# Third feed-forward gate beside the first two, the second feed-forward product near the head of the next TensorE slot, and the residual one slot sooner

### What is the reference?

```python
def shift_tokens(t):                      # second half of the features comes from the token before
    a, s = jnp.split(t, 2, -1)
    s = jnp.pad(s, ((0, 0), (1, 0), (0, 0)))[:, :-1]
    return jnp.concatenate([a, s], -1)

def attn_layer(x, Wqkv, qs, ksc, Wo):      # 16 heads of 64
    ...
    q = l2norm(q) * qs
    k = l2norm(k) * ksc
    ...                                    # rotary tables on q and k
    out = local_attention(q, k, v)         # windows of 32, each sees itself and the one before
    return out.transpose(0, 2, 1, 3).reshape(b, n, INNER) @ Wo

def ffn_layer(x, g, bln, W1, b1, W2, b2):
    mu = x.mean(-1, keepdims=True)
    var = ((x - mu) ** 2).mean(-1, keepdims=True)
    xn = (x - mu) / jnp.sqrt(var + 1e-05) * g + bln
    hg = xn @ W1 + b1                      # 128 -> 2 * 341
    a, gate = jnp.split(hg, 2, -1)
    return a * jax.nn.gelu(gate, approximate=False) @ W2 + b2

for i in range(DEPTH):                     # 6 layers
    x = attn_layer(shift_tokens(x), Wqkv[i], q_scale[i], k_scale[i], Wo[i]) + x
    x = ffn_layer(shift_tokens(x), ln_g[i], ln_b[i], W1[i], b1[i], W2[i], b2[i]) + x
...
x = x + _layernorm(linear_attention(_layernorm(x)))   # the first block, ahead of the layers
x = x + _layernorm(six_layers(_layernorm(x)))
```

### Which lines change?

On VectorE, the third gate of a chunk follows the first two at the chunk's step 3, where it stood at step 4 ahead of the rotation, and the residual stands at step 4, where it stood at step 5. On TensorE, the down product stays in step 4, and stands after the transposes of probabilities and ahead of the output transposes, where it stood after the transposes of q and k. Everything else keeps its place.

```diff
--- before.py
+++ after.py
@@ -686,8 +686,6 @@
                     normalize_out(u)
                 if (u := unit(n, MAX_LAG)) is not None:
                     subtract_max(u)
-                if (f := chunk(n, 4)) is not None:
-                    gated(f, 2)
                 if (f := chunk(n, 1)) is not None:
                     stats(f)
                 if result(n, "stats") == 0:
@@ -701,7 +699,8 @@
                 if (f := chunk(n, 3)) is not None:
                     gated(f, 0)
                     gated(f, 1)
-                if (f := chunk(n, 5)) is not None:
+                    gated(f, 2)
+                if (f := chunk(n, 4)) is not None:
                     residual(f)
                     if f % NCH == 0 and f // NCH < DEPTH - 1:
                         dve.wait_ge(x_ready, f + 1)
@@ -1197,6 +1196,8 @@
                     transpose_probs(u, n)
                 if (f := chunk(n, 3)) is not None:
                     up(f, 2)
+                if (f := chunk(n, 4)) is not None:
+                    down(f)
                 if (u := unit(n, OT_LAG)) is not None:
                     transpose_out(u, n)
                 free_scores(n)
@@ -1212,8 +1213,6 @@
                     project(u)
                 if (u := unit(n, QT_LAG)) is not None:
                     transpose_qk(u, n)
-                if (f := chunk(n, 4)) is not None:
-                    down(f)
                 if (f := chunk(n, 2)) is not None:
                     up(f, 0)
                     up(f, 1)
```

### What does the profiler show before the change?

How to read it: one execution, slowest core, us unless ns; L and a number is a source line. 1 busy time by engine, 2 the same in 40 slices (tenths; PEclk the granted TensorE clock), 3 DMA queues, 4 the chain that set the end, 5 groups by cost and what they waited for, 6 DMA issues and landing times.

```text
span 655.6 us, 30501 instructions; the slowest of 8 cores (647.4 to 655.6 us)
## 1 busy us (share of the span) xinstructions
PE 570.0 (87%) x12120; PEld 453.4 (69%) x12120; DVE 544.6 (83%) x1589; ACT 397.5 (61%) x1088; POOL 470.5 (72%) x482
## 2 busy tenths in 40 slices
PE   5747689999999999889999999999998999999963
PEld 4525567777777777667777777777786777787752
DVE  3688788998898989789999888989988988988634
ACT  1315557667667667466667758567757575847541
POOL 1339978787878877868787978787978786878401
PEclk8767999999999999899999999999998999999986
DMA  6525566554665545655444454344354344334300
GB/s 182 154 75 92 116 133 132 113 100 116 103 129 125 116 98 115 84 124 139 108 101 113 119 133 114 104 111 117 89 126 107 85 95 92 86 82 94 94 2 20
DMA packets 67003, 69.51 MB, mean 106 GB/s; under 512 B 5424, under 2 KB 46640, under 8 KB 66864
## 3 DMA queue, kind: packets, MB, share of 16 engines
q1 hardware_dynamic: 66864, 67.56, 45.4%
HBM read 51.11 MB, written 16.44 MB: 103 GB/s over the span
## 4 chain that ended last, share of the span: by engine, by line
PE 58%; DVE 19%; issue 11%; POOL 1%; ACT 1%; DVEq 0%; POOLq 0%; ACTq 0%
PE bank L1025 10%; PE bank L1186 9%; PE bank L1055 6%; PE bank L1149 6%; PE bank L1161 5%; PE bank L1172 5%; PE bank L1120 5%; PE bank L1102 4%; PE bank L1142 3%; DVE rot_memory L653 3%; DVE sumsq L667 2%; PE bank L1111 2%; DVE o_sb L634 2%; PE bank L1076 1%; DVE scores L619 1%
## 5 line engine op out<-in xcount | busy, mean ns | idle before, releaser
L767 POOL TENSOR_TENSOR rnorm<-floored,half_neg 128x8 f32<-128x8 f32 x120 | 196.9, 1641 | 82.2 <-DVE floored L672 81.6
L894 ACT ACTIVATE square<-bank 128x512 f32<-128x512 f32 x120 | 71.1, 593 | 167.5 <-PE bank L1025 167.5
L785 POOL TENSOR_TENSOR rot_memory<-rot_memory,rnorm 128x512 f32<-128x512 f32 x120 | 125.2, 1044 | 13.8
L1025 PE MATMUL bank<-wqk_hi,xw 128*128 128x512 f32 x240 | 110.0, 459 | 12.1 <-DVE rot_memory L662 4.2
L653 DVE TENSOR_TENSOR rot_memory<-bank,tables 128x512 f32<-128x512 f32 x120 | 82.2, 685 | 15.7 <-ACT square L894 11.5
L776 POOL TENSOR_TENSOR rot_memory<-rot_memory 128x256 f32<-128x256 f32 x120 | 87.6, 730 | 0.0
L1149 PE MATMUL bank<-k_sb,q_sb 64*32 64x64 f32 x3840 | 83.6, 238 | 0.7 <-issue 0.7
L667 DVE TENSOR_REDUCE sumsq<-square 128x8 f32<-128x512 f32 x120 | 81.1, 676 | 0.0
L1172 PE MATMUL bank<-ident,o_sb 128*128 128x128 f32 x240 | 48.8, 285 | 37.1 <-DVE o_sb L634 22.3
L1120 PE MATMUL bank<-ident,rot_memory 128*128 128x128 f32 x480 | 73.7, 277 | 1.2 <-POOL rot_memory L785 1.2
L1102 PE MATMUL bank<-wv,X 128*128 128x256 f32 x240 | 73.5, 389 | 0.0
(11 more groups left out here) (115 smaller groups left out, 1256.9 us busy)
## 6 DMA issues: line engine op xcount, KB each, us to landing
vs_memory<-v_by_token SPq DMA_DIRECT2D x120, 260.0 KB, 4.3
v_by_token<-raw SPq DMA_DIRECT2D x240, 65.0 KB
wqk<-in_Wqk SPq DMA_DIRECT2D x24, 256.0 KB, 5.2
wv<-in_Wv SPq DMA_DIRECT2D x6, 512.0 KB, 6.5
wo<-in_Wo SPq DMA_DIRECT2D x6, 512.0 KB, 6.1
w<-in_W SPq DMA_DIRECT2D x6, 341.0 KB, 4.8
w<-in_W SPq DMA_DIRECT2D x6, 192.0 KB, 3.9
scales<-in_qk_scale SPq DMA_DIRECT2D x6, 128.0 KB, 6.8
```

The costliest lines, as they stand in the source:

```text
L767: pool.tensor_tensor(rnorm[:, u % NORM_RING, :], floored[:, r], half_neg[:, 0:2 * QH], ALU.pow).then_inc(rnorm_done, 1)
L785: pool.tensor_tensor(rot[:, r, 0], rot[:, r, 0], rnorm[:, u % NORM_RING, :, None].broadcast_to([P, 2 * QH, DH]), ALU.mult).then_inc(scaled ...
L1025: last = pe.matmul(dst, xw[:, g % 2, part, :], w[:, l % 2, j].rearrange("p a n -> p (a n)"), start=(i == 0), stop=(i == 2))
```

### How long did it take before?

| | |
|---|---|
| time, median of 3 runs | 655.32 us (655.1 to 655.43) |
| the profiled execution's own time | 657.69 us |
| its span | 655.6 us |
| busy share of the span | PE 87%, DVE 83%, POOL 72%, ACT 61% |
| chain that ended last | PE 58%, DVE 19%, issue 11% |
| PE output transposes L1172, x240 | 48.8 us busy, 37.1 us idle before them, most of it until DVE o_sb L634 |
| down product L1076 on the PE, 256 columns | 1.30 us for the six matmuls, in the chain |
| gate L571 on DVE, median of one | 472 ns |

### What did the forecast say?

The prediction took TensorE and VectorE to set the time in turns, the chain of waits being mostly TensorE's. Its sum was 655.3 - 3.4 (layers) - 1.9 (end) = 650.0 us, range 646.5 to 654.3.

### Faster or slower?

Run time went down by 0.89%.

The changed kernel takes 649.51 us (median of 20 runs) against 655.08 us of the kernel before on the same chip: a ratio of 0.9911, 95% interval 0.989 to 0.9932, or 5.8 us less by the ratio. In the profiled runs the spans of the eight cores lay between 647.4 and 655.6 us before and lie between 638.5 and 646.4 us now.

The account below looks back on a forecast made before the run.

Parts of the forecast that it names:

- the largest term: The 17 chunks before the last: 3.4 us less, mainly from the down product filling TensorE's wait before the output transposes.
- the term of the layers: In the layers: 0.6 us for a layer, from 0.58 + 0.39 less part of 0.66; 3.4 us for 17 chunks.
- the term of the end: At the serial end of the kernel: 1.9 us less, from parts of 1.0, some 0.5 and about 0.4 us.
- the step that failed: Before the output transposes: in every slot TensorE stops until VectorE has written o_sb.
- the listed gap, 0.58 us: In one slot of the stretch read, TensorE stands before the output transposes; filling this was worth about 0.58 us.
- The third kind of slot: Slot with a 0.64 us gap and the down product off the chain: scores and next projection come 0.66 us later.
- pay part back: In the slot with the 0.64 us gap, the earlier residual returns part of the 0.66 us delay; no size given.
- The third gate's 0.39 us: In the slot where VectorE bounds: 0.39 us on the chain, which may fall into VectorE's idle time one slot sooner.
- the last gate: At the kernel's end: it comes before VectorE's two result sums, so the last residual starts 1.0 us earlier.
- The back transpose: Last chunk's transposes at 639.71: no longer wait for the residual of the chunk before, some 0.5 us less.
- the 0.4 us forecast for the first transpose: At the end: the down product no longer stands before the last chunk's first transpose, about 0.4 us less.

### Why was the prediction right, and where it was not?

The forecast was 650.0 us with a range of 646.5 to 654.3; the kernel takes 649.5 us. The direction and the sum were right. The mechanism behind the largest term was named wrongly, and that the sum came within 0.5 us is luck: the term of the layers was too low and the term of the end too high. A layer spans 20 of the program's slots, and in three of them, here slots 5, 11 and 17, TensorE does a down product.

**The main cause.** The down product (1.30 us of TensorE with 256 columns, 0.67 us with the 128 of a layer's last chunk) used to stand at the end of its slot, while in the same slot TensorE stood idle before the output transposes, 0.63 us by the profile's gaps. Now it runs in that idle time. The three slots of a layer became 0.80, 0.67 and 0.79 us shorter. With gate and residual moved as in the change but the product put just behind the transposes, those three slots are as long as before, and the kernel is slower than the old one (ratio 1.0082, 1.0046 to 1.0118). What is won there stays won only because the residual moved too, as told below.

**What the gap was: the step that failed.** The prediction said that TensorE stops before the output transposes in every slot until VectorE has written o_sb, which they transpose. In the three slots o_sb is ready 1.2 to 1.5 us earlier, and only in two of a layer's 20 slots (13 and 19) do the transposes start right behind it (0.06 us, medians). In the three slots they start 0.10 us after ScalarE has copied the keys out of the same PSUM bank, and that copy is late because ScalarE reloads the table of Exp after the third gelu, 1.28 us in the trace. With Identity in place of Gelu, which removes the load and leaves the engines' order alone, the gap fell from 0.63 to 0.20 us in the old kernel, and the change's gain fell from 0.90 to 0.28 us a layer. The Trainium skill, "ScalarE: Activation LUTs", section "What ACT_TABLE_LOAD costs", states about 1283 ns for a load; the trace agrees with 1.28 us. It adds about 1380 ns of drain for each switch; the trace shows none, as ScalarE's next activation starts 0.01 us after the load. The waits on a bank rather than on its columns fit the Trainium skill, "PSUM — Partial Sum Buffer", section "PSUM bank collisions raise a hardware error": the keys are copied out of the half of the bank that the transposes do not write, and the page wants PSUM guarded by bank. No run here lets the two overlap, and none gives the transposes a bank of their own.

The prediction got the fill right with the wrong releaser because an earlier gate delays only VectorE, and VectorE had more than 1 us to spare at that wait.

**The size of the gap.** The prediction took the fill to be worth the listed gap, 0.58 us. Counted from the start of the transposes ahead to the start of the output transposes, TensorE stops for 0.81 us in slots 5 and 17, and that is what the product hides there.

**The third kind of slot.** The prediction charged 1.30 - 0.64 = 0.66 us for putting the product forward in slot 11, taking it for off the chain. Two things were wrong. The product of that slot's chunk, which has one tile, takes 0.67 us and not 1.30, so it fits into the stop. And off the chain or not, in its old place it held up TensorE: the next slot's value projection started as the product ended. The slot became 0.67 us shorter (6.85 to 6.18).

**What was given back.** Not foreseen: the slots behind the down products became 0.39, 0.38 and 0.56 us longer, 1.33 of the 2.26 us won. The product at the end of a slot had also covered the wait for the keys' copy at the head of the next, which now shows as a gap of 0.20 us and costs 0.36 us from start to start. It does so with the product behind the transposes too (3.56 us against 3.18). In slot 18 another 0.18 us is the earlier residual's: it makes o_sb late, the transposes start 0.06 us behind it, and with the residual left in its old place the slot takes 3.56 us rather than 3.74.

**The residual.** The prediction let the earlier residual only "pay part back". With gate and product moved and the residual left, the three slots are just as short, but 0.92 us returns two slots later, where TensorE waits for o_sb behind the 0.97 us residual: 94.74 us a layer against 94.16, and a time that can't be told from the kernel before (ratio 1.0003, 0.9962 to 1.0043). Slot 9 of a layer flips between about 5.13 and 5.63 us in every kernel; without it the whole change is worth 1.03 us a layer, 0.22 of them without the early residual and 0.81 with it. The third gate's 0.39 us on VectorE's part of the chain, taken for gain, is not seen: with the gate alone moved a layer takes 0.02 us less outside slot 9, and the time can't be told from the kernel before (ratio 1.0021, 0.9982 to 1.0061).

**The sums.** Layers: 0.6 us each was forecast, 0.90 measured; all chunks but the last 3.4 us forecast, and 5 x 0.90 for five stretches of 20 slots and 83.29 - 81.86 = 1.43 us for the 19 slots up to the last o_sb make 5.9 us. The first of those stretches spreads by several us from core to core in every kernel, and nothing is read from it. The end: 1.9 us forecast, 0.91 measured (23.02 to 22.11). Of its three parts the last gate held: 1.0 us forecast, 9.76 to 8.83 us = 0.93 measured from the last chunk's back transpose to its residual, and with that gate alone put back the end is 23.13 us again. The back transpose, which no longer waits for the residual of the chunk before, comes 2.64 us after the chunk's first transpose rather than 2.88, 0.24 us for the 0.5 forecast, since it now waits for ScalarE's normalization. And the 0.4 us forecast for the first transpose turned into a loss: from the last o_sb to it, 628.85 - 624.29 = 4.56 us rather than 636.83 - 632.55 = 4.28. The product no longer stands between the result of attention and that transpose (3.16 to 2.71 us), but it now holds up the last output transposes and what follows them (1.12 to 1.85 us). Together 5.9 + 0.9 = 6.8 us by the medians of the profiled cores, or 7.5 us with the layers taken without slot 9; the span of the median core fell by 7.3 us (649.6 to 642.3). On the slowest core of each run 5.8 us (4.5 to 7.2) were measured. Forecast and outcome agree since the low term and the high one offset each other.

### What carries over to other kernels?

Movable work on the bounding engine belongs in front of a wait that it can fill, and what it hid in its old place has to be counted against it: here 1.33 of 2.26 us. Before a gap is put down to the producer of the operands, compare when each of the awaited things was done; where the profile says "issue" or the named engine finished long ago, look at who still reads the bank that is to be written. Look up the length of the work for each of its shapes: here 1.30 us in two slots of a layer and 0.67 us in the third. Parts of such a change may be worth little alone (the third gate 0.02 us a layer, gate and product 0.22) and most together (1.03 us), so a part that shows nothing by itself is not yet refuted. The product moved without the gate, on whose result it waits, was not tried.

### What did the runs show of the hardware?

A switch of ScalarE's function table showed up as idle time of TensorE more than 2 us later, through a PSUM bank that both use: with the loads of 1.28 us gone, 0.43 us of gap (0.63 to 0.20) went in each of three slots a layer. The transposes started 0.10 us after the copy's end in 13 of the 20 slots of a layer before the change (medians), so it is mostly ScalarE's copies of the keys, and not VectorE's results, that release them. In the three slots with the largest gaps (0.93, 0.72 and 1.51 us) the table loads are not to blame: without them these gaps stayed. There ScalarE does a chunk's normalization ahead of the copies, starts it 0.04 us after VectorE's shift for it is ready, and the transposes follow 0.65 us after its end (medians). Putting the copies ahead of the normalization was not tried.
